# Pair sums of a recommender tower on TensorE: full-array products against products of half the partitions

## The edit

The sums are made by products of 64 partitions (two of the four groups) with a column tile of 64 pairs (first kind, 123 pairs) or 32 pairs (second kind, 75 pairs), each half into a bank of its own, so that a fill takes two banks and the ring is two fills deep. Fills hold more samples (11 or 8 instead of 7 or 4), and a drain reads two banks. Per r there are 4 + 6 products instead of 1 + 1. The z of a tile and its first hidden layer now end before the next tile's sums; the second hidden layer follows a tile later. Three hot fields are taken from TensorE already in tile 1, so that tile gathers 23 fields, and the one-hot parts, their buffers and the loads of ids are laid out anew. In later tiles VectorE makes the rows of pairs as groups of fields arrive, the last ones after the last group.

```diff
-HOT_FROM = (2, 2, 2, 2, 3, 3, 3, 3)
+HOT_FROM = (1, 1, 1, 2, 3, 3, 3, 3)
-HOT_GROUPS = ((0, 1), (2,), (3,), (4, 5), (6, 7))
-HOT_BANKS = (6, 7, 6, 7, 7)
+HOT_GROUPS = ((0, 1), (2,), (3, 4), (5, 6, 7))
+HOT_BANKS = (7, 6, 5, 5)
...
-FILLS = [(1, r0, min(7, R - r0)) for r0 in range(0, R, 7)] + [(0, r0, 4) for r0 in range(0, R, 4)]
+HALVES, COL_TILE = 2, (64, 32)
+QH = Q // HALVES
+FILLS = [(1, 0, 11), (1, 11, 11), (1, 22, R - 22)] + [(0, r0, 8) for r0 in range(0, R, 8)]
...
-        blocks = sb("blocks", [P, R, Q, COLS[0]])
+        blocks = sb("blocks", [P, R, QH, COLS[0]])
...
-        RING = (2, 3, 4)
+        RING = (2, 4)
...
                 if k >= len(RING):
-                    pe.wait_ge(bank_drained, fill(g, t, k - 2))
-                width = COLS[c] * Q
+                    pe.wait_ge(bank_drained, fill(g, t, k - 1))
+                pe.nop(nofuse=True)
+                width = COLS[c] * QH
                 for r in range(r0, r0 + n):
-                    last = pe.matmul(banks[0:ROWS[c], RING[k % 3], (r - r0) * width:(r - r0 + 1) * width],
-                                     pairs[c][:, r, :], blocks[:, r, :, COL0[c]:COL0[c] + COLS[c]],
-                                     start=True, stop=True)
+                    for w0 in range(0, ROWS[c], COL_TILE[c]):
+                        ws = slice(w0, min(w0 + COL_TILE[c], ROWS[c]))
+                        for h in range(HALVES):
+                            half = slice(h * (P // HALVES), (h + 1) * (P // HALVES))
+                            last = pe.matmul(banks[ws, RING[k % 2] + h, (r - r0) * width:(r - r0 + 1) * width],
+                                             pairs[c][half, r, ws], blocks[half, r, :, COL0[c]:COL0[c] + COLS[c]],
+                                             start=True, stop=True)
...
-            def tile(g, t, first=False):
-
-                for k in range(P2_FILLS):
-                    sums_fill(g, t, k)
-                if not first:
-                    z2_last(g, t - 1)
-                    z1(g, t - 1, z_ps[:, 0, :]).then_inc(z_made, 1)
-                for k in range(P2_FILLS, len(FILLS)):
-                    sums_fill(g, t, k)
-                    if k == H1_AT:
-                        if first:
-
-                            pe.wait_ge(hot_kept, len(HOT_GROUPS) - 1)
-                        hidden1(g, t - 1)
-                        if first:
-                            hot(len(HOT_GROUPS) - 1)
+            def tile(g, t, first=False, last=False):
+                if first:
+
+                    pe.wait_ge(hot_kept, len(HOT_GROUPS) - 1)
+                for k in range(len(FILLS)):
+                    sums_fill(g, t, k)
                 z2_packed(g, t)
                 z2_first(g, t)
                 if first:
+                    hot(len(HOT_GROUPS) - 1)
+
+                hidden2(g, t - 1)
+                if first:
                     pe.wait_ge(hot_kept, len(HOT_GROUPS))
-                hidden2(g, t - 1, first)
+                if not last:
+                    z2_last(g, t)
+                    z1(g, t, z_ps[:, 0, :]).then_inc(z_made, 1)
+                    hidden1(g, t)
```

More of the change, by code:

```diff
@@ L26 @@
 HOT = range(0, M0)
-HOT_FROM = (2, 2, 2, 2, 3, 3, 3, 3)
-HOT0 = min(HOT_FROM)
-HOT_EARLY = HOT_FROM.count(HOT0)
+HOT_FROM = (1, 1, 1, 2, 3, 3, 3, 3)
+HOT0 = 2
+HOT_FIRST, HOT_EARLY = (sum(t0 <= t for t0 in HOT_FROM) for t in (1, 2))
 HOT_N = (TILES - HOT0) * R
 HOT_CHUNKS = 8
-HOT_GROUPS = ((0, 1), (2,), (3,), (4, 5), (6, 7))
-HOT_BANKS = (6, 7, 6, 7, 7)
+HOT_GROUPS = ((0, 1), (2,), (3, 4), (5, 6, 7))
+HOT_BANKS = (7, 6, 5, 5)
 HOT_PARTS = 2
-PART_CHUNKS = HOT_CHUNKS // HOT_PARTS
 assert sorted(ORDER) == list(range(FIELDS)) and [i for g in HOT_GROUPS for i in g] == list(HOT)
@@ L131 @@
 PACKED_TURNS = (REST_UNIT - U_P2M) // 4
-assert max(n * COLS[c] * Q for c, _, n in FILLS) <= BANK and US <= BANK and max(ROWS) <= P
+assert max(n * COLS[c] * QH for c, _, n in FILLS) <= BANK and US <= BANK and max(ROWS) <= P
 def weights_of(unit):
@@ L203, in dlrm_tower @@
-        hot_parts = (own_parts, sum_parts, weight_parts, own_parts, u_parts, own_parts, u_parts, own_parts)
-        def one_hot(i, h, c, q=range(Q)):
-            at = c * (Q * hot_n(i))
-            return hot_parts[i][h][0:tables[i].shape[0] // HOT_CHUNKS, at + q.start * hot_n(i):at + q.stop * hot_n(i)]
-        HOT_FEATS0 = HOT_PARTS * PART_W
+        OWN = HOT_CHUNKS * Q * HOT_N
+        own_flat = sb("one_hot", [P, OWN])[:, :]
+        sums_flat = sums[:, :, :].rearrange("w u n -> w (u n)")
@@ new lines, in dlrm_tower @@
+        HOT_W = [Q * hot_n(i) for i in HOT]
+        hot_parts = (
+            ((own_flat, 0, 6), (sums_flat, 0, 2)),
+            ((sums_flat, 2 * HOT_W[0], 5), (wr_mem, 0, 3)),
+            ((wr_mem, 3 * HOT_W[1], 4), (own_flat, 0, 4)),
+            ((own_flat, 0, 4), (own_flat, 4 * HOT_W[3], 4)),
+            ((u_flat, 0, 4), (u_flat, 4 * HOT_W[4], 4)),
+            ((own_flat, 0, 4), (own_flat, 4 * HOT_W[5], 4)),
+            ((u_flat, 0, 4), (u_flat, 4 * HOT_W[6], 4)),
+            ((own_flat, 0, 4), (own_flat, 4 * HOT_W[7], 4)))
@@ new lines, in chunks_of, with parts_before @@
+        def chunks_of(i, h):
+            first = sum(n for _, _, n in hot_parts[i][:h])
+            return range(first, first + hot_parts[i][h][2])
+        def one_hot(i, h, c, q=range(Q)):
+            mem, at, _ = hot_parts[i][h]
+            at += (c - chunks_of(i, h).start) * HOT_W[i]
+            return mem[0:tables[i].shape[0] // HOT_CHUNKS, at + q.start * hot_n(i):at + q.stop * hot_n(i)]
+        def parts_before(i, h):
+            mem, at, n = hot_parts[i][h]
+            ends = [HOT_PARTS * j + k + 1 for j in range(i + 1) for k in range(HOT_PARTS)
+                    if (j, k) < (i, h) and hot_parts[j][k][0] is mem
+                    and hot_parts[j][k][1] < at + n * HOT_W[i]
+                    and at < hot_parts[j][k][1] + hot_parts[j][k][2] * HOT_W[j]]
+            return max(ends, default=0)
@@ L241, in hot_ps, with hot_bank @@
         def hot_ps(n, i):
-            at = HOT_GROUPS[n].index(i) * hot_n(i)
+            at = sum(hot_n(j) for j in HOT_GROUPS[n] if j < i)
             return banks[:, HOT_BANKS[n], at:at + hot_n(i)]
-        Z1_BANK, H1_BANKS, H2_BANKS = 0, (2, 3, 4, 6), (7, 1)
+        def hot_bank(n):
+            fields = HOT_GROUPS[n]
+            return banks[:, HOT_BANKS[n], 0:len(fields) * hot_n(fields[0])].rearrange("p (i n) -> p i n", i=len(fields))
+        Z1_BANK, H1_BANKS, H2_BANKS = 0, (2, 3, 4, 5), (7, 1)
         vectors_loaded = sem("vectors_loaded")
@@ L307, in load_hot_ids @@
             def load_hot_ids(i):
[L308 to L312, removed]
+                if slot_after[i] is not None:
+                    sp.wait_ge(hot_ready, (slot_after[i] + 1) * HOT_PARTS)
+                sp.dma_start(slots[i][:, 0:HOT_W[i]],
+                             hot_ids[:, HOT_AT[i]:HOT_AT[i] + HOT_W[i]].broadcast_to([P, HOT_W[i]])).then_inc(
+                    hot_ids_loaded[i], 16)
             def load_hot_tables(n):
@@ L378, in _ @@
             load_hot_tables(2)
-            load_hot_ids(4)
+            sp.wait_ge(hot_ready, 2 * HOT_PARTS)
+            sp.dma_start(wt1_z[:, :, :], wt1[0:2 * H, :].rearrange("(l h) n -> h l n", l=2)).then_inc(top_loaded, 16)
+            sp.dma_start(wt2_sb[:, :, :], wt2.rearrange("(m h) n -> h m n", h=P)).then_inc(top_loaded, 16)
             load_hot_tables(3)
+            move_sums(0, 0, before=False)
             sp.wait_ge(turn_kept, PACKED_TURNS)
@@ L414, in gather @@
                 pool.sem_inc(gather_started, 1)
-                for n, fields in enumerate(GROUPS):
+                for n, fields in enumerate((first, *GROUPS[1:])):
                     done = (late_gathered if late else gathered)[t % 2][n]
-                    for f in fields if n or not late else first:
+                    for f in fields:
                         pool.indirect_dma_start(
@@ L421, in gather @@
                         ).then_inc(done, 16)
-            for t in range(HOT0):
-                gather(0, t)
+            gather(0, 0, first=range(0, SS))
+            gather(0, 1, first=range(HOT_FIRST, SS))
             gather(0, HOT0, late=True, first=range(HOT_EARLY, SS))
@@ L480, in make_one_hot, with transpose @@
                     dve.wait_ge(row_loaded, 16)
[L481 to L486, removed]
                 size = tables[i].shape[0] // HOT_CHUNKS
                 for h in parts:
[L489 to L494, removed]
-                    last.then_inc(hot_ready, 1)
[L497 to L501, removed]
+                    if hot_parts[i][h][0] is wr_mem:
+                        dve.wait_ge(u_kept, FIELDS)
+                    if hot_parts[i][h][0] is u_flat:
+                        dve.wait_ge(turn_made, TURNS)
+                    if parts_before(i, h):
+                        dve.wait_ge(hot_made, parts_before(i, h))
+                    for c in chunks_of(i, h):
```

(117 more changed lines are left out.)

53 lines of the change are left out of this document (23 added, 30 removed).

## The program it belongs to

```python
e = jnp.stack([tbl_f[ids[:, f]] for f in range(26)], axis=1)   # 1024 x 26 x 32
x1 = jnp.einsum('bik,bjk,hij->bhk', e, e, W1) + b1[None, :, None]
x2 = jnp.einsum('bik,bjk,hij->bhk', x1, e, W2) + b2[None, :, None]
z = jnp.sum(jnp.concatenate([x1, x2], axis=1), axis=-1)        # 1024 x 256
h = jnp.maximum(jnp.concatenate([z, dense_ctx], axis=1) @ W_top1 + b_top1, 0.0)
h = jnp.maximum(h @ W_top2 + b_top2, 0.0)
y = h @ W_top3
```

## Where the time went without the edit

| what | value |
|---|---|
| time, median of 3 runs | 258.27 us (258.23 to 265.84) |
| the profiled execution | 258.01 us, its span 256.2 us |
| TensorE matmuls busy (PE) | 236.5 us, 92% |
| weight loads busy (PEld, overlap PE) | 220.1 us, 86% |
| VectorE (DVE) busy | 151.0 us, 59% |
| ScalarE (ACT) busy | 131.4 us, 51% |
| GpSimd (POOL) busy | 164.3 us, 64% |
| chain that ended last, by engine | PE 54%, POOL 30%, issue 9%, DMA 4%, DVE 1% |
| mean granted TensorE clock | 0.993 of full speed |

### One profiled run, no edit

The page is one execution under the profiler, slowest core; times in us unless marked ns, Lnnn a source line. Parts: engine busy times, 40 slices in busy tenths (PEclk is TensorE's granted clock), DMA queues, the critical chain, the costliest instruction groups (busy, mean ns, idle before and its releaser), DMA issues.

```text
span 256.2 us, 6245 instructions
## 1 busy us (share of the span) xinstructions
PE 236.5 (92%) x2491; PEld 220.1 (86%) x2491; DVE 151.0 (59%) x424; ACT 131.4 (51%) x264; POOL 164.3 (64%) x171
## 2 busy tenths in 40 slices
PE   0999995988959999699999999999999999999995
PEld 0466384987759999699999999999999999999994
DVE  7599999998984933570592467059245705921001
ACT  0577716668043625644763585476358547634121
POOL 6777787887777777777777777777777775000000
PEclk9999999999979999999999999999999999999999
DMA  5941202403556120302132121213112121210200
GB/s 139 320 150 37 56 17 50 90 10 96 151 144 205 25 47 15 73 14 59 18 72 49 22 67 25 59 20 68 49 19 64 21 55 19 55 35 10 57 4 1
DMA packets 14896, 15.92 MB, mean 62 GB/s; under 512 B 4956, under 2 KB 12736, under 8 KB 14873
## 3 DMA queue, kind: packets, MB, share of 16 engines
q1 hardware_dynamic: 9625, 12.91, 18.7%
q0 software_dynamic: 5248, 2.70, 6.0%
HBM read 9.91 MB, written 0.00 MB: 39 GB/s over the span
## 4 chain that ended last, share of the span: by engine, by line
PE 54%; POOL 30%; issue 9%; DMA 4%; DVE 1%; ACT 0%; SPq 0%; POOLq 0%
POOL rows L418 30%; PE banks L780 26%; PE banks L788 16%; PE banks L827 3%; PE banks L817 2%; DMA sums<-sums 2%; PE banks L818 2%; PE banks L809 1%; DMA rows<-in_tbl,idx 1%; DVE pairs L526 1%; PE banks L938 1%; DMA idx<-in_ids 1%; PE banks L833 1%; PE banks L807 1%; PE banks L930 0%
## 5 line engine op out<-in xcount | busy, mean ns | idle before, releaser
L418 POOL DMA_INDIRECT rows<-in_tbl,idx x164 | 162.7, 992 | 50.7 <-issue 49.7
L780 PE MATMUL banks<-blocks,pairs 128*123 128x108 f32 (+1 forms) x1024 | 93.2, 250 | 5.2 <-ACT blocks L970 3.1
L780 PEld LDWEIGHTS banks<-blocks,pairs 128*123 128x123 f32 (+1 forms) x1024 | 91.4, 167 | 6.3 <-ACT blocks L970 3.5
L990 ACT ACTIVATE sums<-banks 123x432 f32<-123x432 f32 (+2 forms) x104 | 55.5, 538 | 43.6 <-PE banks L780 40.6
L788 PE MATMUL banks<-sums,wr_mem 115*128 115x128 f32 (+3 forms) x496 | 60.5, 281 | 4.2 <-DMA sums<-sums 3.2
L788 PEld LDWEIGHTS banks<-sums,wr_mem 115*128 115x128 f32 (+3 forms) x496 | 58.3, 196 | 5.1 <-DMA sums<-sums 3.3
L970 ACT ACTIVATE blocks<-feats 32x640 f32<-32x640 f32 (+1 forms) x64 | 36.3, 568 | 12.7 <-DVE banks L509 12.1
L612 DVE TENSOR_TENSOR h_sb<-banks,h_dense 128x512 f32<-128x512 f32 x7 | 4.8, 691 | 52.7 <-PE banks L818 52.7
L526 DVE TENSOR_TENSOR pairs<-banks,feats 128x512 f32<-128x512 f32 (+3 forms) x32 | 33.7, 1054 | 0.0
L520 DVE TENSOR_TENSOR pairs<-banks,feats 128x128 f32<-128x128 f32 (+8 forms) x116 | 30.5, 329 | 0.1
L507 DVE STREAM_TRANSPOSE feats<-rows 128x192 f32<-128x192 f32 (+2 forms) x27 | 14.6, 542 | 21.9 <-DMA rows<-in_tbl,idx 21.9
(11 more groups left out here) (68 smaller groups left out, 185.3 us busy)
## 6 DMA issues: line engine op xcount, KB each, us to landing
rows<-in_tbl,idx POOLq DMA_INDIRECT x164, 2.3
sums<-sums SPq DMA_DIRECT2D x8, 216.0 KB
hot_idx<-in_hot_ids SPq DMA_DIRECT2D x4, 384.0 KB, 5.5
hot_idx<-in_hot_ids SPq DMA_DIRECT2D x4, 320.0 KB, 5.2
hot_tables<-in_tbl SPq DMA_DIRECT2D x8, 125.0 KB
sums<-sums SPq DMA_DIRECT2D x8, 120.0 KB
wr_mem<-in_w_t SPq DMA_DIRECT2D x1, 896.0 KB, 9.6
wr_mem<-in_w_t SPq DMA_DIRECT2D x1, 768.0 KB, 6.1
```

Source lines behind the costliest of these rows:

```text
L418: pool.indirect_dma_start(rows[t % 2][:, f * K:(f + 1) * K], None, tables[f], bass.IndirectOffsetOnAxis(ap=idx[t % 2][:, f:f + 1], axis=0) ...
L780: last = pe.matmul(banks[0:ROWS[c], RING[k % 3], (r - r0) * width:(r - r0 + 1) * width], pairs[c][:, r, :], blocks[:, r, :, COL0[c]:COL0[c ...
L990: act.activation(sums[0:ROWS[c], UNIT0[c]:UNIT0[c] + COLS[c], r0 * Q:(r0 + n) * Q].rearrange("w c (r q) -> w c r q", q=Q), banks[0:ROWS[c] ...
```

## On the chip

The edit cost 31.2% of the run time.

The changed kernel takes 338.75 us (338.05 to 340.72, 4 runs) against 258.25 us before in the same comparison: a ratio of 1.3125, 95% interval 1.3075 to 1.3175. It is 80.5 us slower. The prediction, 244 us in a range of 239 to 256, was wrong in size and in sign.

What follows compares the result with a forecast made beforehand. The prediction took the gathers to bound a faster TensorE: last rows at 213.2, sums begin at 216.3, 8 us of sums to 224.3, an unchanged 18.0 us after, so 242.3 us of span, 244 timed; range 239 to 256.

Steps and rivals of the forecast that it cites:

- sums of 8 us a tile: TensorE's sums of a tile: about 8 us expected, estimated as half of 11.7 and some for drains of twice the width.
- The hot products that the estimate leaned on: TensorE, kernel before: 64 hot products of 192 columns begin 2.60 us apart from the next 64, 41 ns each, sharing the array.
- in slack: Before the last sums: z1, z2 and first hidden layer of the tile before lie ahead in slack; sums begin 216.3.
- The pace of the gathers: Gathers, 1.30 us each: a faster TensorE soon waits for rows; three fewer move VectorE's last rows from 217.1 to 213.2.
- The way named for the other side: TensorE: small weight loads queue; 640 records at half of 41 ns take 13 us, 268 us in all; slower 0.16.
- The new wait that it named: Between z and the hidden layer: a new wait, counted in the slower case's 268 us, without a size of its own.

## Looking back

### Why the prediction was wrong

**The main cause: small products need more instructions than TensorE was given in the time.** With the sums alone put back to full products the kernel took 297.59 us instead of 338.75, so the small products cost 41.2 us, half of the 80.5 us lost. In the changed kernel the records of the sums come in bursts of 126 to 128, one every 3.4 to 4.3 us, with 38.7 us of idle time between them that the profile puts down to no other engine and no data; 128 records are 256 instructions, one 16 KB packet of the instruction queue, and those packets rose from 16 to 54. By the times of these packets in the trace, 30 of the 31 idle stretches end 1.2 to 1.6 us after a packet has landed. Cutting the first kind of product into tiles of 32 pairs too, 896 records a tile instead of 640, doubled that idle time to 78.4 us with 16 packets more, and the time rose to 397.43 us, with bursts of the same length and spacing. So the idle time is waiting for instructions, and its spacing follows their count and not the shape of the products. The transfer of a packet is 0.9 to 1.6 us of the 3.4 us or more; 1.2 to 1.6 us pass behind it, and the next transfer starts only 1.0 to 2.0 us into the burst. Why it does not start sooner stays open, and no run raised the instructions without the records.

**The step that failed first: sums of 8 us a tile.** It was taken as half of the 11.7 us of full products, and some for drains, because the moving columns are halved and small products share the array. (A column before was three quarters zeros, not half.) The array is fast enough for that: 128 records of the second kind ran in 1.36 us in one burst, 10.6 ns each. But 640 records at one packet per 128 are five packets, and the tile's sums measured 18.6 us, 29 ns a record. The hot products that the estimate leaned on, 41 ns a record in the kernel before, lie above that 29 ns, so they could not show the limit. Nor do moving columns set the price: with half the partitions and half the columns, but weights as wide as before, the two halves ran side by side, and still 8 samples took 3.31 us at 1.2 GHz against 1.72 us at 2.4 GHz for full products, no gain in cycles; that kernel took 363.97 us.

**The second step that failed: z and the first hidden layer ahead of the sums "in slack".** They were counted as free. With full products in the new order the time was still some 39 us above that of the kernel before. ScalarE wrote the blocks of the next tile only after this tile's z, and VectorE turned the last rows only after this tile's dense part, so TensorE stood 3.3 us before most tiles' sums (22.9 us in all), and the granted clock then was 0.50 for some 5.6 us, 14.0 us of sums instead of 11.4. With the blocks written ahead of z, and the dense part behind the last rows, both went, all but 1.1 us of the wait, and the time fell to 274.97 us: 22.6 us came back. Some 17 us stay, with waits for z (12.6 us) and for moved sums (6.0 us) in that trace; 8.6 us of the waits for z are a single one, which the mended order itself makes. The 17 us were not taken apart further. With the small products in place the same mending gave only 14.5 us (324.22 us): 4.0 us of the wait moved to the instructions, and the busy time fell by 3.2 us instead of 13.9.

**The pace of the gathers.** The forecast let the last gather set the end, 3.9 us sooner for three gathers fewer. With TensorE's tiles 33 to 36 us apart instead of 22.5, GpSimd waited for ids instead (47.7 us) and has no share in the chain that ended last, where it had 30% before: the gathers set nothing. The saved gathers were real, 161 instead of 164, and worth nothing here.

**The way named for the other side** had the right direction for a cause near the true one: 640 records a tile at 20 ns, 13 us of sums, 268 us. The records came at 29 ns, for want of instructions and not for weight loads in a queue. The new wait that it named, of the hidden layer for z, was there (4.6 us in all), but the dear one was that of the next sums for their blocks, about 6 us a tile with full products (3.3 us of idle time and 2.6 us of slower sums in the profiled execution).

### What to carry to other kernels

Before a product is cut into pieces, count the instructions as well as the columns: here 640 float32 records in a tile that had 128 made TensorE wait for its own program, however fast the array took them. Idle time "issue" between bursts of equal record counts, beside a jump in the instruction queue's packets, is the sign. When an order is changed to use slack, follow what each engine does in program order: one copy put behind this tile's z made every next tile wait, and with full products the half clock behind the wait made it dearer than its length.

### What the runs showed of the hardware that was not expected

TensorE's instructions arrived in packets of 16 KB, 256 instructions, with 3.4 to 4.3 us from one full burst to the next in straight-line code and in the loop alike; a packet's own transfer was 0.9 to 1.6 us of it. The Trainium skill, "Runtime: NRT & Kernel Launch", section Instruction fetch mechanics, states 16 KiB blocks of 256 instructions and calls their cost mostly hidden. The packets agree with that (0.88 MB in 54); the cost here does not, 38.7 us idle at 640 records a tile and 78.4 us at 896.

Two column widths in turn, 64 and 11 pairs, cost 73 ns a record where 64 and 59 cost 31 ns at nearly the same clock (0.50 and 0.56), with 181 or 227 ns from one record to the next at each change of width.

With products of 64 partitions by 123 or 75 pairs the granted clock stayed at 0.50 for all 21.6 us of a tile's sums, with TensorE busy throughout, where full products after the same 3.3 us of idle time were back at 1.00 some 5.6 us after they began.
